# Last block of a Fourier mixing layer: order of the last splits and of the partial mix

## The chip, the cores and the metric

The kernel runs on the eight cores of one Trainium2 chip, each with half of the rows of one image. The metric is the time of one execution in microseconds on the device, that of the slowest core.

## What is computed

The layer takes x (4 images, 512 channels, 128x128) to the frequency domain, runs a two-layer network over the channels of the kept modes (8 groups of 64 channels, 64 x 33 modes), goes back, mixes the channels with a 512x512 matrix and adds x:

```python
Z = jnp.fft.rfft2(x, axes=(-2, -1), norm='ortho')
...
hr, hi = _complex_linear(Zr, Zi, w1_real, w1_imag, b1_real, b1_imag)
hr = jax.nn.gelu(hr, approximate=False)
hi = jax.nn.gelu(hi, approximate=False)
yr, yi = _complex_linear(hr, hi, w2_real, w2_imag, b2_real, b2_imag)
yr = _softshrink(yr, LAM)
yi = _softshrink(yi, LAM)
...
Zr_out = jnp.where(mask, yr, Zr)
Zi_out = jnp.where(mask, yi, Zi)
...
y = jnp.fft.irfft2(Zr_out + 1j * Zi_out, s=(h, w), axes=(-2, -1), norm='ortho')
y = jnp.einsum('oc,bchw->bohw', fuse_w, y)
return x + y
```

The mask is set over the first 64 of 128 row frequencies and the first 33 of 65 column frequencies. The kernel brings in the modes outside the mask with no transform of their own: it writes the result as x plus the transform of the change in the kept modes (d = new mode - old mode), and mixes u = x + change.

## The kernel before, in words

**Blocks and jobs.** The 512 channels are four blocks of 128 (cb = 0 to 3). A list JOBS, written by forward_jobs, holds the work of all blocks in the order in which TensorE does it. A job is (stage, j, cb):

- s1: transform along the row of 8 channels of x (16 jobs per block); s2: along the column (5 jobs); l1, l2: the two layers of the network on 352 modes (6 jobs each). VectorE subtracts the old modes behind l2 (L606, L608), after ScalarE's shrink passes (L533).
- t: transposes of the changed modes into PSUM, copied into the tile V, half by ScalarE (L541, L542) and half by VectorE (L631, L632); t(0) and t(1) fill the first 16 columns of V, t(2) and t(3) the next 16, t(4), which is VectorE's alone, the last.
- i1: the back transform along the column of 8 columns of V (4 jobs). The result is split into a rounded half, E_hi (ScalarE, L551), and the rest, E_lo (VectorE, L616). i1(0) and i1(1) need t(0) and t(1); i1(2) and i1(3) need t(3). i0 is the same for the last column.
- SyncE spills E_hi and E_lo to memory (L262) and loads them back turned as et (L266).
- i2: the back transform along the row of one piece (m, k), tile m of four rows and channel block k. VectorE forms u from it (L589, L593), ScalarE raises u_hi from u (L498), GpSimd takes the rest, u_lo (L698).
- mix: output block o gets three matmuls for each k, u_hi and u_lo against fuse_hi and u_hi against fuse_lo (L379 to L381).

**The order in the last block.** Blocks 0 to 2 are spilled early, so pieces with k < 3 can be done before block 3 is through. The list AHEAD holds the seven pieces that are done inside JOBS: (0,0), (0,1), (0,2), (1,0), (1,1), (0,3), (1,2). At the end of the last block TensorE does t(0), t(1), l2(4), l2(5), i1(0), i1(1), t(2), t(3), t(4), i1(2), i1(3), i0, then mix job 0 (output blocks 0 and 1 of tile 0 over k = 0 to 2: 18 matmuls), four i2 jobs, mix job 1 (output blocks 2 and 3, 18 matmuls). Behind JOBS comes the steady loop (L474 to L488): over the 16 tiles m, and in each over the output blocks o, piece (m + 1, o) and the mix of (m, o).

**What sets the order.** Every engine goes through JOBS in the list's order. PSUM has four slots of two banks, which slots() hands out in turn; a job waits until the evacuation of the slot's last user is done (BEFORE). A mix job keeps its slot. The two slots that are left (I2_SLOTS) serve the pieces of the steady loop. SyncE's queue behind JOBS: spill all of i1(0) and i1(1); spill the first 8 rows (head) of i1(2) and i1(3); wait for these spills; load et for (0, 3) and (1, 3); spill the other rows; load (2, 3); then the loads, stores and x tiles of the loop. Ahead of the steady loop TensorE waits until both I2_SLOTS are free, so until u of all seven early pieces is formed. ScalarE raises u_hi of (0, 2) behind E_hi of i1(2).

Of the kernel before, what the change touches and what calls it, by code (L numbers as in the profile page):

```python
# [57 lines left out]

AHEAD = [(0, k) for k in range(FIRST)] + [(1, 0), (1, 1), (0, CB - 1), (1, 2)]
PIECES = AHEAD + [(m, k) for m in range(TILES) for k in range(CB) if (m, k) not in AHEAD]
TURN = {piece: n for n, piece in enumerate(PIECES)}

# [1 line left out]
def forward_jobs():  # L66

    last = CB - 1
    jobs = [("s1", j, 0) for j in range(S1_JOBS)]

    def last_rows_back(cb):
        return [("i1", 3, cb), ("i0", 0, cb)]

    for cb in range(CB):
        next_s1 = iter([("s1", j, cb + 1) for j in range(S1_JOBS)] if cb < last else [])

        def some_s1(n=1):
            return [job for _, job in zip(range(n), next_s1)]

        for stage, j in MLP_ORDER:
            if cb == last and (stage, j) in I2_BEFORE:
                jobs.append(("i2", I2_BEFORE.index((stage, j)), cb))
            if (stage, j) in S1_PAIR_BEFORE:
                jobs += some_s1(2)
            jobs.append((stage, j, cb))
            if cb == last and (stage, j) == ("s2", 0):  # L90
                jobs += last_rows_back(cb - 1)
        if cb < last:
            jobs += [("i1", 0, cb), ("i1", 1, cb), ("t", 2, cb), ("t", 3, cb), ("t", 4, cb)]
            jobs += some_s1(S1_JOBS) + [("i1", 2, cb)] + (last_rows_back(cb) if cb < last - 1 else [])
        else:
            jobs += [("i1", 0, cb), ("i1", 1, cb), ("t", 2, cb), ("t", 3, cb), ("t", 4, cb), ("i1", 2, cb)] + last_rows_back(cb)
            jobs += [("mix", 0, cb)] + [("i2", j, cb) for j in range(FIRST, len(AHEAD))] + [("mix", 1, cb)]
    return jobs

def slots():

    free, slot_of, before, user = [0, 1, 2, 3], [], [], {}
    for n, (stage, _, _) in enumerate(JOBS):
        slot = free.pop(0)
        if stage != "mix":
            free.append(slot)
        slot_of.append(slot)  # L110
        before.append(user.get(slot))
        user[slot] = n
    return slot_of, before, free

JOBS = forward_jobs()
SLOT, BEFORE, I2_SLOTS = slots()
DONE = {job: n + 1 for n, job in enumerate(JOBS)}

def spectral_mix(nc, xw, xp, mlp, bias, fuse_t, const, out, spill):
# [9 lines left out]
    with ExitStack() as ctx:  # L131
# [215 lines left out]
        def _(pe):  # L347
            mm = nc.tensor.matmul

            def taken(stage, j, cb):  # L350

                n = j + 1
                counts = {"s1": {"b_act": n, "b_dve": n}, "s2": {"z_act": n, "z_dve": n}, "l1": {"h_act": n}, "l2": {"y_act": n},
                          "t": {"v_act": min(n, T_JOBS - 1), "v_dve": n}, "i0": {"e0_act": n}, "i1": {"e_dve": n}, "i2": {"u_ready": n}, "mix": {}}[stage]
                return {name: cb * PER[name] + v for name, v in counts.items()}

            def inverse_w(m, k):

                turn = TURN[m, k]
                if turn == 0:  # L360
                    pe.wait_ge(g_ready, 1)
                if m < 2 and k < FIRST - 1:
                    pe.wait_ge(et_early_in[m], (FIRST - 1) * 16)
                elif m < 2 and k < FIRST:
                    pe.wait_ge(et_third_in[m], 16)
                elif m < ETB and k < FIRST:
                    pe.wait_ge(et_early_in[m], FIRST * 16)
                else:
                    pe.wait_ge(et_in[m % ETB], et_loads(m) * 16)
                if turn >= len(AHEAD) + 2:  # L370
                    pe.wait_ge(u_ready, turn - 1)
                for h in range(TH):
                    last = mm(i2_out(m, k)[:, h, :, :], et[m % ETB][:, h, k * P:(k + 1) * P], g_parts[:, :, :], start=True, stop=True)  # L373
                return last
# [12 lines left out]
            def forward_job(n, stage, j, cb):  # L387
# [18 lines left out]
                elif stage == "s2":  # L406

                    wait_for(taken("s1", S1_JOBS - 1, cb))
                    if j == 0 and cb == 0:
                        pe.wait_ge(const_in, 16)  # L410
                    for i in range(min(8, KW - 8 * j)):
                        kw = 8 * j + i
                        o = bank(n, i // 4)[:, (i % 4) * P:(i % 4 + 1) * P]
                        real_only = kw == KN
                        last = mm(o, Bw[:, cb % 2, kw, :], f_hr, start=True, stop=real_only)  # L415
                        if not real_only:
                            last = mm(o, Bw[:, cb % 2, KW + kw, :], f_hi, start=False, stop=True)  # L417
                elif stage in ("l1", "l2"):

                    if stage == "l1":  # L420
                        layer, src = 0, modes[:, :, j * LN:(j + 1) * LN]
                        wait_for(taken("s2", ((j + 1) * LN - 1) // KH // 8, cb))
                    else:
                        layer, src = 2, hid[:, j % 2, :, :]
                        wait_for(taken("l1", j, cb))
                    if j == 0:
                        pe.wait_ge(wneg_ready, cb + 1)
                    for i in range(2):
                        last = mm(bank(n, i)[:, 0:LN], mlp_w[:, cb % 2, layer + i, :], src[:, i, :], start=True, stop=True)  # L429
                elif stage == "t":  # L430

                    wait_for({})
                    if j % 2 == 0:
                        pe.wait_ge(d_ready, cb * L_JOBS - (-min(16 * (j // 2 + 1), KW) * KH // LN))
                    cols = [(j % 2, 16 * (j // 2) + 2 * i) for i in range(8)] if j < T_JOBS - 1 else [(0, KW - 2), (1, KW - 2)]
                    for i, (g, kw) in enumerate(cols):
                        last = nc.tensor.transpose(bank(n, i // 4)[:, (i % 4) * P:(i % 4 + 1) * P],  # L437
                                                   modes[:, g, kw * KH:(kw + 2) * KH], ident)
                elif stage == "i0":

                    wait_for(taken("t", T_JOBS - 1, cb))
                    last = mm(bank(n, 0)[:, 0:P], V[:, KN, :], g_h, start=True, stop=True)
                elif stage == "i2":

                    wait_for({})
                    last = inverse_w(*PIECES[j])
                elif stage == "mix":

                    wait_for({})
                    if j == 0:  # L450
                        pe.wait_ge(fuse_hi_ready, 1)
                        pe.wait_ge(fuse_lo_ready, 1)
                    for k in range(FIRST):
                        parts_ready(0, k)
                    for o in (2 * j, 2 * j + 1):
                        for k in range(FIRST):
                            last = mix(0, o, k)
                else:

                    kw0 = 2 * I1_KW * j  # L460
                    wait_for(taken("t", 2 * (kw0 // 16) + 1, cb))
                    for i in range(2):
                        last = mm(bank(n, i), g_h, V[:, kw0 + i * I1_KW:kw0 + (i + 1) * I1_KW, :], start=True, stop=True)  # L463
# [3 lines left out]
            for n, job in enumerate(JOBS):  # L467
                forward_job(n, *job)

            for slot in I2_SLOTS:  # L470
                n = max(n for n in range(len(JOBS)) if SLOT[n] == slot)
                for name, v in taken(*JOBS[n]).items():
                    pe.wait_ge(evac[name], v)
            for m in range(TILES):  # L474
                for o in range(CB):
                    if m + 1 < TILES and (m + 1, o) not in AHEAD:
# [14 lines left out]
        def _(act):  # L491
# [6 lines left out]
                copy(u_hi[m % 2][:, k, :], u[m % 2][:, k, :], ACT.Copy).then_inc(uhi_ready, 1)  # L498

            def forward_job(n, stage, j, cb):  # L500
                if stage == "mix":
                    return
                if stage == "i2":

# [41 lines left out]
                else:  # L546
# [2 lines left out]
                        spilled_modes(act, s - EB)  # L549
                    both = ps[:, 2 * SLOT[n]:2 * SLOT[n] + 2, :].rearrange("p a (m c) -> p (a m) c", c=P)  # L550
                    copy(E_hi[:, s % EB, :, :], both, ACT.Copy).then_inc(evac["e_act"], 1)  # L551
                    if (j, cb) == (2, CB - 1):
                        raise_u(0, FIRST - 1)

            for n, job in enumerate(JOBS):
                if job == ("s1", S1_JOBS - 1, 0):
                    act.wait_ge(const_in, 16)
                    copy(g_parts[:, 0, :], g_w, ACT.Copy).then_inc(g_hi_ready, 1)
                if job == ("s2", 0, 2):
                    act.wait_ge(fuse_in, 16)  # L560
                    copy(fuse_hi[:, :, :], fuse_raw[:, :, :], ACT.Copy).then_inc(fuse_hi_ready, 1)
# [5 lines left out]
        def _(dve):  # L567
# [25 lines left out]
                nc.vector.tensor_tensor(rows, i2_out(m, k)[:, :, 1, :], rows, ALU.add).then_inc(u_ready, 1)  # L593

            def forward_job(n, stage, j, cb):
                if stage in ("i0", "mix", "l1"):
                    return
                if stage == "i2":
                    form_u(*PIECES[j], ahead=True)
# [35 lines left out]
                        copy(v[0:64], d[:, 0:2, 0, :])  # L635
                        copy(v[64:128], d[:, 0:2, 1, :]).then_inc(evac["v_dve"], 1)

            for n, job in enumerate(JOBS):
                if job == ("s2", 0, 0):
                    dve.wait_ge(g_hi_ready, 1)  # L640
                    nc.vector.tensor_tensor(g_parts[:, 1, :], g_w, g_parts[:, 0, :].bitcast(fp32), ALU.subtract).then_inc(g_ready, 1)
# [111 lines left out]
```

## Time and profile before

| | us |
|---|---|
| median of three runs | 503.42 (486.19 to 524.29) |
| profiled execution | 487.14 |
| its span, slowest core | 485.4 |
| TensorE busy in the span | 448.0 (92%) |
| VectorE, ScalarE, GpSimd busy | 292.4, 191.2, 93.2 |

The profile is of one execution on its slowest core. The span runs from the core's first to its last instruction; the execution's time has a little around it.
### The profile page before, as it was taken

What the parts mean: (1) busy time and instruction counts of PE and PEld (TensorE: products, weight loads), DVE (VectorE), ACT (ScalarE), POOL (GpSimd) and SP (SyncE); (2) the same over time, 40 slices, a digit from 0 to 9 for tenths busy, and PEclk for the clock granted to TensorE, in tenths of its full rate; (3) what the DMA queues carried; (4) which work ended last, traced back from release to release, by engine and by line L of the source; (5) the groups of instructions that cost most, each with busy time, mean ns of one, the idle gap of its engine ahead of it and who ended that gap; (6) DMA issues with size and microseconds to landing.
All of it is one profiled execution on the core that took longest, in us unless ns stands there. A gap on an engine that the chain in (4) does not pass through costs nothing.

```text
span 485.4 us, 9811 instructions; the slowest of 8 cores (480.9 to 485.4 us)
## 1 busy us (share of the span) xinstructions
PE 448.0 (92%) x3992; PEld 365.7 (75%) x3992; DVE 292.4 (60%) x594; ACT 191.2 (39%) x368; POOL 93.2 (19%) x93
## 2 busy tenths in 40 slices
PE   2569999899998999989996889999999999999996
PEld 2569888578785887758763568888888888888885
DVE  0222356743567445684588487777777777777762
ACT  1122567735677456774696222221222122112210
POOL 2000000100001000000020154334433443344330
PEclk9997999999999999999999999999999999999999
DMA  7999148895455945867214479777777776765113
GB/s 205 325 342 322 57 146 256 291 290 197 150 214 198 337 184 168 274 259 259 59 49 174 101 232 286 270 241 245 251 261 258 235 255 219 241 218 221 72 59 130
DMA packets 49563, 103.76 MB, mean 214 GB/s; under 512 B 3056, under 2 KB 35824, under 8 KB 41584
## 3 DMA queue, kind: packets, MB, share of 16 engines
q1 hardware_dynamic: 49072, 102.08, 62.8%
q0 software_dynamic: 448, 1.06, 0.9%
q8 instruction: 32, 0.52, 0.5%
q14 instruction: 11, 0.09, 0.1%
HBM read 69.58 MB, written 33.55 MB: 212 GB/s over the span
## 4 chain that ended last, share of the span: by engine, by line
PE 77%; DVE 9%; DMA 6%; ACT 3%; issue 3%; POOL 1%; SPq 1%; DVEq 0%; POOLq 0%
PE ps L379 12%; PE ps L381 12%; PE ps L380 12%; PE ps L429 10%; PE ps L404 10%; PE ps L415 6%; PE ps L417 6%; PE ps L373 6%; DMA xbuf<-xw 6%; PE ps L463 3%; DVE E_lo L616 2%; ACT shrunk L533 2%; DVE modes L606 2%; PE ps L437 1%; DVE V L631 1%
## 5 line engine op out<-in xcount | busy, mean ns | idle before, releaser
L379 PE MATMUL ps<-u_hi,fuse_hi 128*128 128x512 f32 x256 | 101.0, 395 | 2.9 <-POOL u_lo L698 1.9
L380 PE MATMUL ps<-u_lo,fuse_hi 128*128 128x512 f32 x256 | 100.8, 394 | 0.0
L381 PE MATMUL ps<-u_hi,fuse_lo 128*128 128x512 f32 x256 | 100.7, 394 | 0.0
L404 PE MATMUL ps<-cst,xbuf 128*64 128x66 f32 x2048 | 73.3, 234 | 20.0 <-DMA xbuf<-xw 15.9
L404 PEld LDWEIGHTS ps<-cst,xbuf 128*64 128x64 f32 x2048 | 68.5, 147 | 28.0 <-issue 21.8
L698 POOL TENSOR_TENSOR u_lo<-fuse_raw,u_hi 128x512 fp32r<-128x512 f32 x32 | 41.7, 1305 | 108.6 <-ACT u_hi L498 96.0
L379 PEld LDWEIGHTS ps<-u_hi,fuse_hi 128*128 128x128 f32 x256 | 48.2, 188 | 12.1 <-issue 2.5
L381 PEld LDWEIGHTS ps<-u_hi,fuse_lo 128*128 128x128 f32 x256 | 48.2, 188 | 10.8
L380 PEld LDWEIGHTS ps<-u_lo,fuse_hi 128*128 128x128 f32 x256 | 48.2, 188 | 8.4
L498 ACT ACTIVATE u_hi<-modes 128x512 fp32r<-128x512 f32 x32 | 20.2, 632 | 87.0 <-DVE modes L593 87.0
L698 POOL TENSOR_TENSOR u_lo<-modes,u_hi 128x512 fp32r<-128x512 f32 x32 | 41.2, 1288 | 67.3 <-ACT u_hi L498 52.6
L415 PE MATMUL ps<-cst,Bw 128*128 128x128 f32 x264 | 51.3, 276 | 0.3
L589 DVE SCALAR_TENSOR_TENSOR modes<-ps,e,xbuf 128x128 f32<-128x128 f32 x128 | 36.0, 344 | 24.1 <-PE ps L373 24.1
L417 PE MATMUL ps<-cst,Bw 128*128 128x128 f32 x256 | 49.5, 274 | 0.0
L498 ACT ACTIVATE u_hi<-fuse_raw 128x512 fp32r<-128x512 f32 x32 | 20.2, 632 | 73.2 <-DVE fuse_raw L593 73.2
L621 DVE COPY Bw<-ps 128x264 f32<-128x264 f32 x64 | 25.9, 428 | 37.1 <-PE ps L404 36.7
L606 DVE TENSOR_TENSOR modes<-shrunk,modes 128x704 f32<-128x704 f32 x24 | 21.4, 892 | 44.2 <-ACT shrunk L533 44.2
L589 DVE SCALAR_TENSOR_TENSOR fuse_raw<-ps,e,xbuf 128x128 f32<-128x128 f32 x128 | 36.0, 344 | 19.3 <-PE ps L373 18.5
L533 ACT ACTIVATE shrunk<-ps,shrink_b 128x352 f32<-128x352 f32 x96 | 44.9, 560 | 5.7 <-PE ps L429 5.2
L373 PEld LDWEIGHTS ps<-g_parts,et 128*128 128x128 f32 x256 | 38.9, 188 | 6.5 <-issue 0.9
L415 PEld LDWEIGHTS ps<-cst,Bw 128*128 128x128 f32 x264 | 40.9, 191 | 3.7 <-DVE E_lo L616 0.5
L373 PE MATMUL ps<-g_parts,et 128*128 128x256 f32 x256 | 41.4, 285 | 0.8 <-DMA et<-spill 0.7
(49 smaller groups left out, 519.8 us busy)
## 6 DMA issues: line engine op xcount, KB each, us to landing
xbuf<-xw SPq DMA_DIRECT2D x31, 1024.0 KB, 8.5
et<-spill SPq DMA_DIRECT2D x64, 256.0 KB, 5.2
xbuf<-xp SPq DMA_DIRECT2D x16, 1024.0 KB, 9.1
out<-ot_even SPq DMA_DIRECT2D x8, 1024.0 KB, 6.9
spill<-E_hi SPq DMA_DIRECT2D x14, 512.0 KB, 4.5
spill<-E_lo SPq DMA_DIRECT2D x14, 512.0 KB, 4.7
out<-modes SPq DMA_DIRECT2D x7, 1024.0 KB, 7.0
xbuf<-xw SPq DMA_DIRECT2D x2, 512.0 KB, 8.0
```

What stands on the lines that cost most here:

```text
L373: last = mm(i2_out(m, k)[:, h, :, :], et[m % ETB][:, h, k * P:(k + 1) * P], g_parts[:, :, :], start=True, stop=True)
L379: mm(mix_out(o), w_hi, u_hi[m % 2][:, k, :], start=(k == 0), stop=False)
L380: mm(mix_out(o), w_hi, u_lo[m % 2][:, k, :], start=False, stop=False)
L381: return mm(mix_out(o), w_lo, u_hi[m % 2][:, k, :], start=False, stop=(k == CB - 1))
L404: last = mm(bank(n, i // 4)[h0:h0 + H // 2, (i % 4) * SN:(i % 4 + 1) * SN], xc[:, q % XB, c0 + i, h0:h0 + H // 2], f_w, start=True, stop=True)
L415: last = mm(o, Bw[:, cb % 2, kw, :], f_hr, start=True, stop=real_only)
L417: last = mm(o, Bw[:, cb % 2, KW + kw, :], f_hi, start=False, stop=True)
L429: last = mm(bank(n, i)[:, 0:LN], mlp_w[:, cb % 2, layer + i, :], src[:, i, :], start=True, stop=True)
L498: copy(u_hi[m % 2][:, k, :], u[m % 2][:, k, :], ACT.Copy).then_inc(uhi_ready, 1)
L533: last = copy(shrunk[:, j % 2, sign, i, :], bank(n, i)[:, 0:LN], ACT.Relu, scale=1.0 - 2 * sign, bias=shrink_b[:, sign, i:i + 1])
L589: last = nc.vector.scalar_tensor_tensor(rows[:, h, :], i2_out(m, k)[:, h, 0, :], e0[:, k, m * TH + h:m * TH + h + 1], x_in_tile[:, h, :], ...
L698: nc.gpsimd.tensor_tensor(u_lo[m % 2][:, k, :], u[m % 2][:, k, :], u_hi[m % 2][:, k, :].bitcast(fp32), ALU.subtract).then_inc(ulo_ready, 1)
```

## The change

In the last block, and only there: u_hi of (0, 2) is raised ahead of t(0)'s copies on ScalarE; on ScalarE and VectorE the copies of t(2) and t(3) into V stand ahead of the split of i1(1) (the list COPIES, which only these two engines follow); the first half of mix job 0 stands between t(3) and t(4) on TensorE, its second half (mix_next 0) behind i1(3); i0 follows that, then piece (1, 0), then the first half of mix job 1, then piece (0, 3), the second half, (1, 1) and (1, 2). AHEAD is (0,0), (0,1), (0,2), (1,0), (0,3), (1,1), (1,2). The slots are handed out in another order behind t(3), so mix 0 takes the slot of i1(0). The wait ahead of the steady loop is gone; instead each of its first two pieces waits for the last user of its own slot.

```diff
-AHEAD = [(0, k) for k in range(FIRST)] + [(1, 0), (1, 1), (0, CB - 1), (1, 2)]
+AHEAD = [(0, k) for k in range(FIRST)] + [(1, 0), (0, CB - 1), (1, 1), (1, 2)]
...
-            jobs += [("i1", 0, cb), ("i1", 1, cb), ("t", 2, cb), ("t", 3, cb), ("t", 4, cb), ("i1", 2, cb)] + last_rows_back(cb)
-            jobs += [("mix", 0, cb)] + [("i2", j, cb) for j in range(FIRST, len(AHEAD))] + [("mix", 1, cb)]
+            jobs += [("i1", 0, cb), ("i1", 1, cb), ("t", 2, cb), ("t", 3, cb), ("mix", 0, cb), ("t", 4, cb), ("i1", 2, cb), ("i1", 3, cb)]
+            jobs += [("mix_next", 0, cb), ("i0", 0, cb), ("i2", FIRST, cb), ("mix", 1, cb), ("i2", FIRST + 1, cb), ("mix_next", 1, cb)]
+            jobs += [("i2", j, cb) for j in range(FIRST + 2, len(AHEAD))]
...
-    for n, (stage, _, _) in enumerate(JOBS):
+    for n, (stage, j, cb) in enumerate(JOBS):
+        if stage == "mix_next":
+            slot_of.append(None)
+            before.append(None)
+            continue
...
+        if (stage, j, cb) == ("t", 3, CB - 1):
+            free = [free[0], free[2], free[3], free[1]]
...
+COPIES = list(JOBS)
+COPIES.remove(("i1", 1, CB - 1))
+COPIES.insert(COPIES.index(("t", 3, CB - 1)) + 1, ("i1", 1, CB - 1))
...
                 if turn >= len(AHEAD) + 2:
                     pe.wait_ge(u_ready, turn - 1)
+                elif turn >= len(AHEAD):
+                    user = max(n for n in range(len(JOBS)) if SLOT[n] == I2_SLOTS[turn - len(AHEAD)])
+                    for name, v in taken(*JOBS[user]).items():
+                        pe.wait_ge(evac[name], v)
...
+                elif stage == "mix_next":
+                    for k in range(FIRST):
+                        last = mix(0, 2 * j + 1, k)
...
-                    for o in (2 * j, 2 * j + 1):
-                        for k in range(FIRST):
-                            last = mix(0, o, k)
+                    for k in range(FIRST):
+                        last = mix(0, 2 * j, k)
...
-            for slot in I2_SLOTS:
-                n = max(n for n in range(len(JOBS)) if SLOT[n] == slot)
-                for name, v in taken(*JOBS[n]).items():
-                    pe.wait_ge(evac[name], v)
...
-                    if (j, cb) == (2, CB - 1):
-                        raise_u(0, FIRST - 1)
-
-            for n, job in enumerate(JOBS):
+
+            for job in COPIES:
+                n = JOBS.index(job)
...
+                if job == ("t", 0, CB - 1):
+                    raise_u(0, FIRST - 1)
...
-            for n, job in enumerate(JOBS):
+            for job in COPIES:
+                n = JOBS.index(job)
```

The order of the instructions shows it at three places. TensorE before, from l2(4) and l2(5) of the last block (`hid`, mlp_w) to the first mix matmuls; `V, cst` are the i1 jobs and `cst, modes` the transposes:

```order
L429 MATMUL ps<-hid,mlp_w 128x352 x4
L463 MATMUL ps<-V,cst 128x512 x4
L437 MATMUL ps<-cst,modes 128x128 x18
L463 MATMUL ps<-V,cst 128x512 x4
L442 MATMUL ps<-cst,V 128x128
L379 MATMUL ps<-u_hi,fuse_hi 128x512
L380 MATMUL ps<-u_lo,fuse_hi 128x512
L381 MATMUL ps<-u_hi,fuse_lo 128x512
```

And in the change, from the same jobs on:

```order
L446 MATMUL ps<-hid,mlp_w 128x352 x4
L482 MATMUL ps<-V,cst 128x512 x4
L454 MATMUL ps<-cst,modes 128x128 x16
L396 MATMUL ps<-u_hi,fuse_hi 128x512
L397 MATMUL ps<-u_lo,fuse_hi 128x512
L398 MATMUL ps<-u_hi,fuse_lo 128x512
```

The mix has moved up between t(3) and the two transposes of t(4), which stand behind its ninth matmul, ahead of i1(2).

VectorE before, from the last two subtractions to the last splits (`E_lo` is a split, `V` a copy of a t job):

```order
L608 TENSOR_TENSOR modes<-modes,shrunk 128x2x352
L616 TENSOR_TENSOR E_lo<-ps,E_hi 128x1024 x2
L631 COPY V<-ps 64x8x64
L632 COPY V<-ps 64x8x64
L631 COPY V<-ps 64x8x64
L632 COPY V<-ps 64x8x64
L635 COPY V<-ps 64x128
L636 COPY V<-ps 64x128
L616 TENSOR_TENSOR E_lo<-ps,E_hi 128x1024 x2
```

In the change:

```order
L624 TENSOR_TENSOR modes<-modes,shrunk 128x2x352
L632 TENSOR_TENSOR E_lo<-ps,E_hi 128x1024
L647 COPY V<-ps 64x8x64
L648 COPY V<-ps 64x8x64
L647 COPY V<-ps 64x8x64
L648 COPY V<-ps 64x8x64
L632 TENSOR_TENSOR E_lo<-ps,E_hi 128x1024
L651 COPY V<-ps 64x128
L652 COPY V<-ps 64x128
L632 TENSOR_TENSOR E_lo<-ps,E_hi 128x1024 x2
```

One of the two splits has moved from ahead of the four V copies to behind them.

ScalarE before, from the shrink passes of l2(4) and l2(5) to i0's copy (`u_hi` is a raise, here of (0, 2)):

```order
L533 ACTIVATE shrunk<-ps,shrink_b 128x352 x8
L551 ACTIVATE E_hi<-ps 128x1024 x2
L541 ACTIVATE V<-ps 64x8x64
L542 ACTIVATE V<-ps 64x8x64
L541 ACTIVATE V<-ps 64x8x64
L542 ACTIVATE V<-ps 64x8x64
L551 ACTIVATE E_hi<-ps 128x1024
L498 ACTIVATE u_hi<-fuse_raw 128x512
L551 ACTIVATE E_hi<-ps 128x1024
L545 ACTIVATE e<-ps 128x64
```

In the change, from the raise on:

```order
L513 ACTIVATE u_hi<-fuse_raw 128x512
L556 ACTIVATE V<-ps 64x8x64
L557 ACTIVATE V<-ps 64x8x64
L556 ACTIVATE V<-ps 64x8x64
L557 ACTIVATE V<-ps 64x8x64
L548 ACTIVATE shrunk<-ps,shrink_b 128x352 x8
L566 ACTIVATE E_hi<-ps 128x1024
L556 ACTIVATE V<-ps 64x8x64
L557 ACTIVATE V<-ps 64x8x64
L556 ACTIVATE V<-ps 64x8x64
L557 ACTIVATE V<-ps 64x8x64
L566 ACTIVATE E_hi<-ps 128x1024 x3
```

The raise has moved ahead of the V copies of t(0) and t(1), and the second E_hi behind those of t(2) and t(3).

## Rows read from the trace of the kernel before

**Rows 1.** The page's head.

```profile
span 485.4 us, 9811 instructions; the slowest of 8 cores (480.9 to 485.4 us)
```

**Rows 2.** Busy time by stage, core 6: length, engines' busy us, PEclk, DMA share, GB/s.

```profile
262.00:272.00 10.00, 5.90 (x12) 2.71 (x13) 5.12 (x8) 3.91 (x7) 1.27 (x1) 0.83 0.44 157
...
303.00:480.00 177.00, 177.00 (x868) 148.85 (x867) 127.25 (x314) 32.86 (x52) 67.08 (x53) 1.00 0.63 215
```

**Rows 3.** Timeline of TensorE, core 6: start, busy us, instruction, [idle before, releaser].

```profile
255.78 3.67 PE L463 MATMUL ps<-V,cst 128*128 128x512 f32 x8 [1.29 <-DVE V L632]
259.76 2.16 PE L437 MATMUL ps<-cst,modes 128*128 128x128 f32 x18 [0.30 <-DVE modes L608]
265.01 5.37 PE L463 MATMUL ps<-V,cst 128*128 128x512 f32 x8 [3.10 <-DVE V L632]
...
271.69 0.47 PE L379 MATMUL ps<-u_hi,fuse_hi 128*128 128x512 f32 x1 [1.08 <-POOL u_lo L698]
...
275.89 1.10 PE L373 MATMUL ps<-g_parts,et 128*128 128x256 f32 x8
277.71 1.51 PE L373 MATMUL ps<-g_parts,et 128*128 128x256 f32 x8 [0.71 <-DMA et<-spill]
280.23 0.50 PE L379 MATMUL ps<-u_hi,fuse_hi 128*128 128x512 f32 x1 [1.02 <-DVE modes L593]
...
286.54 0.63 PE L373 MATMUL ps<-g_parts,et 128*128 128x256 f32 x4
...
291.22 0.47 PE L379 MATMUL ps<-u_hi,fuse_hi 128*128 128x512 f32 x1 [0.82 <-POOL u_lo L698]
```

**Rows 4.** The same, i1(2) and i1(3) on core 1, then on core 7.

```profile
262.39 6.70 PE L463 MATMUL ps<-V,cst 128*128 128x512 f32 x8 [3.09 <-DVE V L632]
...
262.23 3.67 PE L463 MATMUL ps<-V,cst 128*128 128x512 f32 x8 [3.09 <-DVE V L632]
```

**Rows 5.** Timeline of VectorE, core 6.

```profile
259.64 2.35 DVE L616 TENSOR_TENSOR E_lo<-ps,E_hi 128x1024 fp32r<-128x1024 f32 x2
...
264.17 0.69 DVE L632 COPY V<-ps 64x512 f32<-64x512 f32 x1
...
271.47 1.22 DVE L616 TENSOR_TENSOR E_lo<-ps,E_hi 128x1024 fp32r<-128x1024 f32 x1 [0.54 <-ACT E_hi L551]
276.57 1.13 DVE L589 SCALAR_TENSOR_TENSOR modes<-ps,e,xbuf 128x128 f32<-128x128 f32 x4 [3.87 <-PE ps L373]
...
278.33 1.12 DVE L589 SCALAR_TENSOR_TENSOR modes<-ps,e,xbuf 128x128 f32<-128x128 f32 x4
...
283.00 0.69 DVE L593 TENSOR_TENSOR modes<-ps,modes 128x512 f32<-128x512 f32 x1
285.36 1.38 DVE L653 TENSOR_TENSOR ot_even<-ps,xbuf 128x512 f32<-128x512 f32 x2 [1.67 <-PE ps L381]
287.21 1.13 DVE L589 SCALAR_TENSOR_TENSOR modes<-ps,e,xbuf 128x128 f32<-128x128 f32 x4 [0.47 <-PE ps L373]
```

**Rows 6.** Timeline of ScalarE, core 6.

```profile
254.10 3.66 ACT L533 ACTIVATE shrunk<-ps,shrink_b 128x352 f32<-128x352 f32 x8
...
269.58 0.62 ACT L498 ACTIVATE u_hi<-fuse_raw 128x512 fp32r<-128x512 f32 x1
```

**Rows 7.** Timeline of SyncE's queue, core 6.

```profile
274.69 0.94 SPq L266 DMA_DIRECT2D et<-spill  x2
```

**Rows 8.** DMA issues, core 6, 250 to 310 us: count, KB each, median us to landing.

```profile
spill<-E_lo SPq DMA_DIRECT2D x2, 512.0 KB, 3.7
```

**Rows 9.** Timeline of TensorE, input stage: core 1, then core 6.

```profile
17.02 2.09 PE L404 MATMUL ps<-cst,xbuf 128*64 128x66 f32 x64 [2.42 <-DMA xbuf<-xw]
...
22.05 3.10 PE L404 MATMUL ps<-cst,xbuf 128*64 128x66 f32 x64 [1.95 <-DMA xbuf<-xw]
```

**Rows 10.** Busy time and granted clock around these: core 1, then core 6.

```profile
17.02:19.10 2.08, 2.08 (x64) 1.94 (x64) 0.43 (x1) 0.39 (x1) 1.11 (x4) 1.00 0.97 339
...
23.00:24.00 1.00, 1.00 (x23) 1.00 (x22) 0.43 (x1) 0.39 (x1) 0.00 (x0) 0.50 1.09 319
```

More of the change, by code:

```diff
@@ L353, in taken @@
                 counts = {"s1": {"b_act": n, "b_dve": n}, "s2": {"z_act": n, "z_dve": n}, "l1": {"h_act": n}, "l2": {"y_act": n},
-                          "t": {"v_act": min(n, T_JOBS - 1), "v_dve": n}, "i0": {"e0_act": n}, "i1": {"e_dve": n}, "i2": {"u_ready": n}, "mix": {}}[stage]
+                          "t": {"v_act": min(n, T_JOBS - 1), "v_dve": n}, "i0": {"e0_act": n}, "i1": {"e_dve": n}, "i2": {"u_ready": n}, "mix": {}, "mix_next": {}}[stage]
                 return {name: cb * PER[name] + v for name, v in counts.items()}
@@ L500, in forward_job @@
             def forward_job(n, stage, j, cb):
-                if stage == "mix":
+                if stage in ("mix", "mix_next"):
                     return
@@ L595, in forward_job @@
             def forward_job(n, stage, j, cb):
-                if stage in ("i0", "mix", "l1"):
+                if stage in ("i0", "mix", "mix_next", "l1"):
                     return
```

## The prediction

> **What bounds the kernel now.** I read the page first, then the busy time by stage, then the timeline of each engine where the stages change over, and last the clock of the other cores. The profiled execution took 487.14 us, 1.74 us more than its span of 485.4 us [rows 1], which is the slowest core's (core 6), and all times below are that core's unless another is named. The median of the runs shown, 503.42 us, stands 16.28 us above this execution (they reach from 486.19 to 524.29); the trace holds nothing of that surplus, so the sum is made against 487.14 and forecasts an execution of that kind.
>
> From 303 us to 480 us TensorE is busy 177.00 of 177.00 us; between 262 and 272 us it is busy 5.90 of 10 [rows 2]. So after the change-over TensorE alone sets the end, and what the change can win is what TensorE loses between the first i1 job of the last block (255.78 us) and its last wait (291.22 us). Rows 3 name these losses: 1.29 and 3.10 us for V, 0.30 us for the last shrink, 1.08 us for u_lo of piece (0, 2), 0.71 us for the spilled modes of piece (0, 3), 1.02 us for u of (1, 1), 0.82 us for u_lo of (1, 3): 8.32 us [rows 3]. Beside them, the clock: behind the 3.10 us wait, which itself follows transposes, the granted clock is 0.83 over 262 to 272 us [rows 2] and the eight passes of i1(2) and i1(3) take 5.37 us against 3.67 us for the same eight at 255.78 [rows 3]: 1.70 us. That is uneven over the cores: core 1 took 6.70 us for them, core 7 3.67 us, behind the same 3.09 us wait [rows 4]. Even if all of it went, 10.0 us or 2.1% would be won.
>
> **The change, step by step, on core 6.**
>
> *u_hi of (0, 2) is raised ahead of t(0).* ScalarE's eight shrink passes run to 257.76 us with no idle time ahead of them, and VectorE's last subtraction and t(2) hang on these [rows 3, 6]. One raise is 0.62 us [rows 6], so t(2) starts at 259.76 + 0.62 = 260.38. What it buys: u_lo follows its raise by 2.1 us (269.58 to 271.69) [rows 3, 6], so it is there long before the first mix, which waited 1.08 us for it.
>
> *V ahead of the second split.* Before, VectorE forms two E_lo (2.35 us from 259.64) and only then copies V, from 261.99 to 264.86 [rows 5]. Now one E_lo (1.18 us) stands ahead: 260.24 + 1.2 = 261.44, by when t(2) is done (eight of eighteen transposes of 2.16 us from 260.38: 261.4). The four copies take the same 2.87 us: 264.3. i1(2), which needs them, could start at 264.4 instead of 265.01. The step wins little by itself, because the raise has used up half of it.
>
> *The first part of the mix and t(4) in the gap.* TensorE is through t(3) at about 262.3. Nine mix matmuls follow (27 take from 280.23 to 286.54, so 0.234 us each [rows 3], 2.1 us): 264.4; two transposes: 264.6. Here i1(2) starts, with V there. The 3.10 us wait is gone, TensorE has worked all the time since 260.38, and I take the full clock: the pair ends at 264.6 + 3.67 = 268.3, not at 270.38. Of these 2.1 us 1.7 are the clock's and 0.4 V's. The new order makes i1(3) wait for E_lo(1) (PSUM slot): E_hi(1) now follows the V copies on ScalarE. The two halves of E took 2.31 us behind i1(3) (270.38 to 272.69) [rows 3, 5], so with copies that end between 263.9 and 264.3 E_lo(1) ends between 266.2 and 266.6, and i1(3) wants it at 266.3: a cost of 0 to 0.3 us. I take 0, as both engines have the copies done in this time.
>
> *The spill of the last modes.* E_lo(3) ended at 272.69, the loads that must follow its spill were issued at 274.69, and (0, 3) started at 277.71, 5.02 us behind E_lo(3) [rows 3, 5, 7]. Nothing in the change shortens this: 268.3 + 2.3 + 5.0 = 275.6. Between 268.1 and 275.6 TensorE now has the second mix part (2.1), i0 (0.3), piece (1, 0) (0.5) and the third part (2.1): 5.0 us. **A wait of 2.5 us for the spilled modes is left; it takes the place of the 0.71 us one.** What is queued behind it on TensorE is the fourth part and (1, 1), which need nothing from it but stand behind it.
>
> *From (0, 3) to the steady loop.* VectorE starts on a piece 0.68 us behind its first matmul (276.57 against 275.89, the piece ahead), and 4.01 us after VectorE starts, the mix can read both halves (287.21 to 291.22) [rows 3, 5]. So the mix of (0, 3) can start at 275.6 + 4.7 = 280.3; TensorE has the fourth part and two pieces until then (to 279.2) and waits 1.1 us. Three parts of that mix: 282.4, where piece (1, 3) starts (before: 286.54). VectorE, though, forms (1, 1) from 278.9 and (1, 2) behind it, 1.76 us each (276.57 to 278.33), to 282.4, and two finishing additions (1.38 us) stand ahead of (1, 3) in its order [rows 5]: 283.8. With 4.01 us the mix of (1, 3) starts at **287.8, against 291.22: 3.4 us earlier**. Without VectorE in the way it would be 282.4 + 4.7 = 287.1, 4.1 us.
>
> *The slot waits.* Piece (1, 3) waited for u of all seven early pieces ahead of the whole loop; in the trace that was over at 283.7 and cost nothing. In the new order u of (1, 2) comes at 282.4 and the mix is ready at 280.3, so the old form would cost 2.1 us; the new one costs nothing. The swap of (0, 3) and (1, 1) gives up 0.5 us of work that would fill the 2.5 us wait, but puts (0, 3) first on VectorE.
>
> Behind 291.22 TensorE never waits, and its loads and stores are released by its own progress, so the rest moves as a whole. Sum: 485.4 - 3.4 = 482.0 us of span, 487.14 - 3.4 = **483.7 us**.
>
> **Rivals.**
>
> *The clock falls in the new wait.* For it: cores 1 and 6 lost clock behind the 3.1 us wait [rows 3, 4], and in the input stage core 6 ran at 0.50 (1.2 GHz) at 23 us, behind a wait of only 1.95 us. Against it: core 1 waited 2.42 us in the same stage and kept 1.00 (2.4 GHz) through the next burst [rows 9, 10]. The price: at i1 the loss was 1.70 to 3.03 us [rows 3, 4], but 1.1 us of it falls into the wait for u_lo of (0, 3), and 0.5 us at least comes through that piece's own passes: 0.5 to 1.9 us, so 484.2 to 485.6. The Trainium skill (TensorE: Matmul & The Clock Gate, "HAM oscillation — how this bites in real kernels") tells of a kernel in which each burst of matmuls that follows a wait for a transfer starts at half clock; by that rule this rival would be the forecast. Core 1's row speaks against it here, core 6's for it. Chance 0.13.
>
> *The clock falls at i1(2) all the same.* t(2) and t(3) are still transposes behind a wait (0.9 us now), and only 2.1 us of mix stand between them and i1(2). Then 1.70 to 3.03 us of the gain are not won: 485.4 to 486.7. Chance 0.10.
>
> *VectorE is not in the way of (1, 3).* The finishing additions fall elsewhere, and 4.1 us are won: 483.0. Chance 0.07.
>
> *Slower than before: the spill of the second split.* E_lo(1) now ends at 266.2 instead of 261.99, and SyncE lets no load of (0, 3) go before that 512 KB spill has landed. It took 3.7 us [rows 8], which gives 269.9, and the last spill is back at 272.6. From 6.4 us on it would decide, and from 6.4 + 3.4 = 9.8 us on the kernel is slower than before (10.5 us: 487.8). Against it: the stretch behind 266 us moves little else. Chance 0.04.
>
> **How the numbers follow.** The forecast has 0.64, with 482.3 to 485.2 as its own range (a few tenths for i1(3), 0.95 us between the lowest run, 486.19, and the profiled one, each way). The range of all reaches below to the fourth case's 483.0 less 2 us, since the cores of one execution end 4.5 us apart [rows 1] and the slowest need not be as late again, and above to 486.7 plus about 1.8 for the slow side: 481.0 to 488.5. Measurement tells 2% from no change, 9.7 us: faster by that needs nearly all of the 10.0 us (0.03), slower by it has no mechanism here (0.03), so within 2% has 0.94.
>
> **What would show it.** In the profile after: t(2) 0.6 us later behind the l2 jobs; no wait of TensorE ahead of i1(2) and its eight passes in 3.7 us; E_lo(3) to (0, 3) still 5.0 us, with TensorE waiting 2 to 3 us for et there; a wait of about 1 us for u_lo of (0, 3) and of 1 to 2 us for u_lo of (1, 3); from the first i1 job to the mix of (1, 3) 32 us instead of 35.4; no wait behind. The forecast is wrong if the clock is below 1.00 behind 260 us, if (0, 3) comes more than 7.5 us behind i1(3), or if waits appear in the steady loop.

## The result, and the profile after

The changed kernel took 492.77 us, the median of twelve runs (484.10 to 543.37), against 494.93 us for twelve runs of the kernel before (486.18 to 524.29). In half of these runs of the changed kernel two or four cores of one die show a lower mean clock (499 us and more), as in part of the runs of before, which moves both medians; compared without them the ratio is **0.9961, 95% interval 0.9944 to 0.9978**: 1.9 us of about 487 are won, where 3.4 us were forecast. The profiled execution took 484.79 us, with core 4 the slowest:

```profile
span 483.0 us, 9811 instructions; the slowest of 8 cores (477.5 to 483.0 us)
```

Of the 2.4 us by which this span is shorter than the one before (485.4 us), 1.42 us are chance: core 4 reaches the first i1 job of the last block at 254.36 us, core 6 of the kernel before reached it at 255.78 [rows 3]. The one edit ahead of that job, the raise, makes nothing earlier there, and the cores of one execution reach it up to 3 us apart (251.31 to 254.36 us here, 252.78 to 255.78 before).

The timeline of TensorE on core 4, which answers to [rows 3] (L482 are the i1 jobs, L454 the transposes, L390 the i2 pieces, L396 a mix):

```profile
254.36 3.67 PE L482 MATMUL ps<-V,cst 128*128 128x512 f32 x8 [1.29 <-DVE V L648]
258.87 1.94 PE L454 MATMUL ps<-cst,modes 128*128 128x128 f32 x16 [0.84 <-DVE modes L624]
...
262.99 3.74 PE L482 MATMUL ps<-V,cst 128*128 128x512 f32 x8
...
274.00 0.72 PE L390 MATMUL ps<-g_parts,et 128*128 128x256 f32 x4 [2.44 <-DMA et<-spill]
...
278.02 1.25 PE L390 MATMUL ps<-g_parts,et 128*128 128x256 f32 x8
...
287.57 0.47 PE L396 MATMUL ps<-u_hi,fuse_hi 128*128 128x512 f32 x1 [1.98 <-POOL u_lo L715]
...
288.35 0.81 PE L390 MATMUL ps<-g_parts,et 128*128 128x256 f32 x4
```

The 3.10 us wait for V is gone and i1(2) and i1(3) take 3.74 us, at full clock; the wait for the spilled modes is 2.44 us, as forecast. But from (0, 3) to the pieces behind the fourth mix part 4.02 us pass, not 2.6, and there is no wait left for u_lo of (0, 3). The same rows of core 0 show what was forecast:

```profile
273.26 0.70 PE L390 MATMUL ps<-g_parts,et 128*128 128x256 f32 x4 [2.41 <-DMA et<-spill]
...
275.86 1.10 PE L390 MATMUL ps<-g_parts,et 128*128 128x256 f32 x8
...
278.01 0.47 PE L396 MATMUL ps<-u_hi,fuse_hi 128*128 128x512 f32 x1 [1.05 <-POOL u_lo L715]
...
285.26 0.47 PE L396 MATMUL ps<-u_hi,fuse_hi 128*128 128x512 f32 x1 [1.23 <-POOL u_lo L715]
```

The busy time by stretch of core 0, then of core 4, says why (the third number from the end is the granted clock):

```profile
270.00:280.00 10.00, 6.53 (x34) 5.21 (x33) 5.89 (x16) 1.90 (x3) 3.39 (x3) 1.00 0.71 236
280.00:293.00 13.00, 11.77 (x62) 9.76 (x61) 10.82 (x27) 3.16 (x5) 6.01 (x6) 1.00 0.85 226
...
270.00:280.00 10.00, 7.56 (x32) 6.06 (x31) 4.29 (x13) 1.26 (x2) 2.54 (x2) 0.83 0.72 238
280.00:293.00 13.00, 10.91 (x45) 8.32 (x44) 10.67 (x26) 3.16 (x5) 6.33 (x5) 0.87 0.88 237
```

On core 4 the granted clock falls to 0.50 twice: behind the wait for the spilled modes, and once more behind the wait for u_lo of (1, 3). Such a drop is called a fall from here on. The first happened on five of the eight cores (2, 3, 4, 6, 7), the second on four of these. To compare cores that start the last block at different times, I count from the first i1 job of the block to the core's end. The kernel before: 227.9 us on core 7, which kept its clock at i1(2), and 229.3 to 230.4 on the others. The changed kernel: 225.5 to 225.7 us on cores 0, 1 and 5, 226.8 on core 2 with one fall, 228.4 to 228.8 on the four with two. The first part, to the mix of (1, 3), is 31.6 to 31.8 us without a fall and 33.0 to 33.4 with one; the rest is 193.8 to 194.1 and 195.4. So each fall costs about 1.5 us, and the slowest core has two of them.

### The profile page after: what moved, and what is told of

The parts are those of the page before. It is cut to its first block, busy times and chain, and to the rows that moved or that the text cites. A ratio compares the mean times of both kernels' runs of the same rounds, so it can differ in the third digit from the quotient of the medians.

```text
span 483.0 us, 9811 instructions; the slowest of 8 cores (477.5 to 483.0 us)
## 1 busy us (share of the span) xinstructions
PE 447.3 (93%) x3992; PEld 365.4 (76%) x3992; DVE 292.6 (61%) x594; ACT 191.5 (40%) x368; POOL 93.4 (19%) x93
## 4 chain that ended last, share of the span: by engine, by line
PE 78%; DVE 8%; DMA 7%; ACT 3%; issue 2%; POOL 1%; SPq 0%; DVEq 0%; POOLq 0%
PE ps L396 12%; PE ps L398 12%; PE ps L397 12%; PE ps L446 10%; PE ps L421 9%; DMA xbuf<-xw 6%; PE ps L432 6%; PE ps L434 6%; PE ps L390 6%; PE ps L482 3%; DVE E_lo L632 2%; ACT shrunk L548 2%; DVE modes L622 2%; PE ps L454 2%; DVE modes L624 1%
## 5 line engine op out<-in xcount | busy, mean ns | idle before, releaser
L396 PE MATMUL ps<-u_hi,fuse_hi 128*128 128x512 f32 x256 | 102.5, 401 | 2.0 <-POOL u_lo L715 2.0
L398 PE MATMUL ps<-u_hi,fuse_lo 128*128 128x512 f32 x256 | 101.9, 398 | 0.0
L421 PE MATMUL ps<-cst,xbuf 128*64 128x66 f32 x2048 | 71.7, 231 | 18.9 <-DMA xbuf<-xw 17.8
L421 PEld LDWEIGHTS ps<-cst,xbuf 128*64 128x64 f32 x2048 | 67.0, 144 | 26.9 <-issue 17.4
L396 PEld LDWEIGHTS ps<-u_hi,fuse_hi 128*128 128x128 f32 x256 | 48.9, 191 | 11.2 <-issue 2.9
L390 PEld LDWEIGHTS ps<-g_parts,et 128*128 128x128 f32 x256 | 39.2, 190 | 8.7 <-issue 3.4
L390 PE MATMUL ps<-g_parts,et 128*128 128x256 f32 x256 | 41.8, 286 | 2.6 <-DMA et<-spill 2.4
```

The costliest lines, as they stand in the source:

```text
L396: mm(mix_out(o), w_hi, u_hi[m % 2][:, k, :], start=(k == 0), stop=False)
L398: return mm(mix_out(o), w_lo, u_hi[m % 2][:, k, :], start=False, stop=(k == CB - 1))
L421: last = mm(bank(n, i // 4)[h0:h0 + H // 2, (i % 4) * SN:(i % 4 + 1) * SN], xc[:, q % XB, c0 + i, h0:h0 + H // 2], f_w, start=True, stop=True)
```

## The experiments

Nine variants of the changed kernel and one of the kernel before were timed against the kernel before. "To the end" is the count just named, from the first i1 job of the last block to the core's end, as a mean over the eight cores of the profiled execution with its range; a core with a fall is one whose clock fell in that stretch.

| run | ratio (95%) | to the end, us | cores with a fall |
|---|---|---|---|
| kernel before | 1 | 229.5 (227.9 to 230.4) | 7 |
| changed kernel | 0.9961 (0.9944 to 0.9978) | 227.3 (225.5 to 228.8) | 5 |
| e1_fill | 0.9922 (0.9906 to 0.9938) | 225.6 (225.3 to 226.0) | 0 |
| e2_vback | 0.9991 (0.9976 to 1.0006) | 228.9 (226.9 to 229.9) | 6 |
| e3_raise_t2 | 0.9956 (0.9940 to 0.9972) | 226.9 (225.0 to 229.8) | 6 |
| e4_before_fill | 0.9987 (0.9975 to 0.9999) | 228.3 (227.7 to 229.6) | 2 |
| e5_oldwait | 1.0020 (0.9998 to 1.0042) | 229.6 (228.5 to 230.9) | 8 |
| e6_swapback | 0.9939 (0.9915 to 0.9962) | 227.0 (226.2 to 227.8) | 8 |
| e7_early | none (too few runs) | 225.4 (224.8 to 226.3) | 8 |
| e8_early_raise | 0.9911 (0.9878 to 0.9944) | 225.1 (224.6 to 226.0) | 8 |
| e9_raise_fill | 0.9911 (0.9883 to 0.9940) | 225.0 (224.8 to 225.3) | 0 |
| e10_early_raise_fill | 0.9892 (0.9856 to 0.9927) | 223.1 (223.0 to 223.2) | 0 |

My theory was that the wait for the spilled modes costs little by itself, and that the half clock behind it took back most of what was missing. The rival was that the wait, and so the transfer, is the cost, and the clock a bystander.

**e1_fill: work in the new wait.**

```diff
                     wait_for({})
+                    if PIECES[j] == (0, CB - 1):
+                        for h in 4 * list(range(TH)):
+                            mm(i2_out(0, CB - 1)[:, h, :, :], et[1][:, h, 0:P], g_parts[:, :, :], start=True, stop=True)
                     last = inverse_w(*PIECES[j])
```

> The changed kernel with four extra copies of a back transform (16 matmuls, about 1.9 us) on TensorE ahead of piece (0, 3), written into that piece's own PSUM slot and overwritten by it; the output is the same. Clock theory (in the changed kernel the clock falls to 0.50 behind the 2.4 us wait for the spilled modes on five of eight cores, which costs 1.4 us there and on four of these 1.4 us more behind the next waits): the clock stays 1.00 on all cores, the first i1 job to the last wait for u_lo takes 31.7 us on every core (33.1 to 33.4 on the five before), the rest 193.8 us, and the slowest core ends 1.5 to 2.8 us earlier, ratio to the kernel before about 0.991 (the changed kernel: 0.996). Rival, the wait itself is the cost, through the transfer, and the clock falls for another reason: the same spans as the changed kernel, ratio 0.996.

TensorE's timeline on the slowest core, 2 (L465 are the extra matmuls):

```profile
272.15 2.00 PE L465 MATMUL ps<-g_parts,et 128*128 128x256 f32 x16
...
274.75 0.74 PE L390 MATMUL ps<-g_parts,et 128*128 128x256 f32 x4 [0.59 <-DMA et<-spill]
...
279.53 0.47 PE L396 MATMUL ps<-u_hi,fuse_hi 128*128 128x512 f32 x1 [1.05 <-POOL u_lo L718]
...
286.79 0.47 PE L396 MATMUL ps<-u_hi,fuse_hi 128*128 128x512 f32 x1 [1.24 <-POOL u_lo L718]
```

Its busy time and granted clock in the two stretches shown above for the changed kernel:

```profile
270.00:280.00 10.00, 8.36 (x51) 7.20 (x50) 5.54 (x16) 1.36 (x4) 2.56 (x2) 1.00 0.75 238
280.00:293.00 13.00, 11.77 (x59) 9.68 (x59) 11.43 (x30) 3.13 (x5) 6.45 (x5) 1.00 0.73 181
```

(0, 3) starts 19.65 us behind the first i1 job, as in the changed kernel (19.64 on core 4), so the transfer's time is untouched and the rival is refuted. No core loses clock from 270 us to 293 us, the second fall is gone with the first, and every core ends 225.3 to 226.0 us behind the first i1 job, as cores 0, 1 and 5 of the changed kernel did (225.5 to 225.7). The gain is 3.8 us with the clock held and 1.9 us without, so half of it was lost to the clock.

**e2_vback: the V order undone.**

```diff
-COPIES.remove(("i1", 1, CB - 1))
-COPIES.insert(COPIES.index(("t", 3, CB - 1)) + 1, ("i1", 1, CB - 1))
```

> The changed kernel with one part undone: the copies of t(2) and t(3) into V stand behind the split of i1(1) again on ScalarE and VectorE. Theory (with the mix in the gap, V decides when i1(2) starts, and E_lo(3), the spill and (0, 3) follow): i1(2) starts 1.0 us later (TensorE waits about 1 us for V), (0, 3) and the end too, 1.0 us over the changed kernel, ratio to the kernel before about 0.998. Rival, the V order is worth nothing, since the gap is filled: within 0.2 us of the changed kernel.

Core 7, the slowest:

```profile
264.73 3.67 PE L480 MATMUL ps<-V,cst 128*128 128x512 f32 x8 [1.00 <-DVE V L646]
```

As the theory said: a 1.00 us wait for V, and on cores without a fall 226.9 us to the end (cores 2 and 5) against 225.6: 1.3 us. Without the V order the gain of the change is 0.1%, and its interval includes no gain at all; six cores lose clock here and five in the changed kernel, so the 1.3 us of the cores without a fall are the cleaner figure.

**e3_raise_t2: the raise of (0, 2) later.**

```diff
-                if job == ("t", 0, CB - 1):
+                if job == ("t", 2, CB - 1):
                     raise_u(0, FIRST - 1)
```

> The changed kernel with u_hi of (0, 2) raised ahead of t(2)'s copies on ScalarE instead of ahead of t(0)'s, where ScalarE is idle for 2.2 us. Theory (the early raise delays the shrink passes, the subtraction and t(2) by 0.62 us): TensorE's wait ahead of t(2) falls from 0.83 to 0.3 us, and all that follows comes 0.5 to 0.6 us earlier, ratio about 0.995. Rival, the delay is taken up by a later wait: the same time as the changed kernel.

Core 0, which kept its clock:

```profile
259.82 1.94 PE L454 MATMUL ps<-cst,modes 128*128 128x128 f32 x16 [0.31 <-DVE modes L624]
...
286.96 0.47 PE L396 MATMUL ps<-u_hi,fuse_hi 128*128 128x512 f32 x1 [1.25 <-POOL u_lo L715]
```

The wait ahead of t(2) is back at 0.31 us, and the mix of (1, 3) starts 31.1 us behind the first i1 job, not 31.7. On the cores without a fall (0 and 4) the 0.5 us are won; the ratio can't tell this run from the changed kernel, as six cores lose clock.

**e4_before_fill: the kernel before with work in its wait for V.**

```diff
                     kw0 = 2 * I1_KW * j
+                    if (j, cb) == (2, CB - 1):
+                        wait_for({})
+                        for i in (0, 1, 0):
+                            mm(bank(n, i), g_h, V[:, i * I1_KW:(i + 1) * I1_KW, :], start=True, stop=True)
                     wait_for(taken("t", 2 * (kw0 // 16) + 1, cb))
```

> The kernel before with three extra matmuls of i1's kind (six passes, 2.6 us at full clock) on TensorE in its 3.1 us wait for V, written into i1(2)'s own PSUM slot and overwritten by it; the output is the same. Clock theory: the eight passes of i1(2) and i1(3) take 3.7 us on all cores (5.1 to 6.7 on seven of eight before), and the slowest core ends 1.4 to 1.7 us earlier, ratio about 0.997, as much as the whole change. Rival, the clock falls whatever TensorE does there: passes and time as in the kernel before.

Core 3:

```profile
263.25 3.67 PE L467 MATMUL ps<-V,cst 128*128 128x512 f32 x8
```

i1(2) and i1(3) take 3.67 us on all eight cores, and six cores end 227.7 to 228.0 us behind the first i1 job, as core 7 of the kernel before did. On two, 3 and 4, the clock now falls 23 us behind the first i1 job, in the mix behind the 1.02 us wait for u, and they end 1.6 us later than the six. So the clock's part of what the 3.10 us wait cost is shown core by core, but the ratio gives 0.6 us, not the 1.4 to 1.7 expected. In the profiled execution the slowest core, 3, is one of the two; whether the same holds in the other executions is not shown.

**e5_oldwait: one wait for all early pieces again.**

```diff
-                elif turn >= len(AHEAD):
-                    user = max(n for n in range(len(JOBS)) if SLOT[n] == I2_SLOTS[turn - len(AHEAD)])
-                    for name, v in taken(*JOBS[user]).items():
-                        pe.wait_ge(evac[name], v)
...
+            for slot in I2_SLOTS:
+                n = max(n for n in range(len(JOBS)) if SLOT[n] == slot)
+                for name, v in taken(*JOBS[n]).items():
+                    pe.wait_ge(evac[name], v)
             for m in range(TILES):
```

> The changed kernel with the old slot wait: TensorE waits ahead of the whole steady loop until u of all seven early pieces is formed, instead of each of the first two pieces for its own slot. Theory (in the new order u of (1, 2) is formed about 2 us behind the point at which the mix of (0, 3) is ready): the wait ahead of that mix grows from 1.05 to 3.1 us, the first i1 job to the last wait takes 33.5 us where the clock holds instead of 31.7 us, and the clock falls more often behind the longer wait; 1.9 us or more over the changed kernel, ratio 1.000 or above. Rival, the slot wait is over early, as it was in the kernel before: same as the changed kernel, 0.996.

Core 1:

```profile
280.86 0.47 PE L392 MATMUL ps<-u_hi,fuse_hi 128*128 128x512 f32 x1 [3.29 <-DVE modes L609]
```

The wait ahead of the mix of (0, 3) is 3.2 to 3.3 us on all cores and every core loses clock at least once. Without the narrower slot wait the whole change is worth nothing.

**e6_swapback and e7_early: the waits moved about.** The first puts (1, 1) ahead of (0, 3) again (the first two lines below), the second also makes (1, 3) an early piece, done behind (1, 2) (the last line). In the second, and in the two runs built on it, SyncE's later loads also wait for that early job, as (1, 3) is no longer a piece of the loop; that edit is not shown.

```diff
-AHEAD = [(0, k) for k in range(FIRST)] + [(1, 0), (0, CB - 1), (1, 1), (1, 2)]
+AHEAD = [(0, k) for k in range(FIRST)] + [(1, 0), (1, 1), (0, CB - 1), (1, 2)]
...
+AHEAD = [(0, k) for k in range(FIRST)] + [(1, 0), (1, 1), (0, CB - 1), (1, 2), (1, CB - 1)]
```

> The changed kernel with (1, 1) ahead of (0, 3) again, so (1, 1) and the last mix part fill the wait for the spilled modes, and (0, 3) and (1, 2) follow. Theory (the chain from E_lo(3) over spill, load, (0, 3) and its u_lo sets the mix of (0, 3); TensorE's waiting is only moved about): the 2.4 us wait for et is gone or below 0.3 us, (0, 3) still starts 19.6 us behind the first i1 job, and one wait of about 4 us stands ahead of its mix, which starts at 24.3 us as before; the last wait for u_lo falls by 0.5 us or more, as VectorE has only (1, 2) between. The clock then falls behind the 4 us wait on most cores: 0 to 1.5 us over the changed kernel. Rival, filling the wait wins its 2.4 us: ratio 0.991.

> The order of the run before this one, and piece (1, 3) as an eighth early piece, behind (1, 2) and ahead of the mix of (0, 3). Theory: (1, 3) takes the slot of (0, 3) once u of that is formed (about 22.4 us behind the first i1 job), so the 4 us wait falls into two of about 1.6 us, and VectorE has (1, 3) behind it 2 us earlier than in the changed kernel; the last wait for u_lo, 1.2 to 2.0 us, is gone, and from 24.3 us on TensorE doesn't wait. Where the clock holds that is 1.2 us under the changed kernel's best cores; ratio 0.990 to 0.993, as the clock may fall in the two waits. Rival, the last wait comes back elsewhere (out_ready, slots): 0.996.

e6_swapback, core 7:

```profile
274.75 1.15 PE L390 MATMUL ps<-g_parts,et 128*128 128x256 f32 x8
279.49 0.47 PE L396 MATMUL ps<-u_hi,fuse_hi 128*128 128x512 f32 x1 [3.58 <-POOL u_lo L715]
...
287.38 0.47 PE L396 MATMUL ps<-u_hi,fuse_hi 128*128 128x512 f32 x1 [0.31 <-POOL u_lo L715]
```

e7_early, core 6:

```profile
277.80 0.74 PE L394 MATMUL ps<-g_parts,et 128*128 128x256 f32 x4 [1.49 <-DVE fuse_raw L613]
...
279.90 0.47 PE L400 MATMUL ps<-u_hi,fuse_hi 128*128 128x512 f32 x1 [1.36 <-POOL u_lo L719]
```

In e6_swapback (0, 3) starts 19.75 us behind the first i1 job without a wait of its own, and its mix at 24.5 us, as in the changed kernel: the chain through spill, load and u_lo sets that point, and the order on TensorE only moves the wait. The rival, 2.4 us won (0.991), is refuted. The clock falls on all eight cores in or behind the 3.58 us, yet once each, and the last wait is shorter, so the run came out level with the changed kernel or a little below it (the intervals overlap), not above it as I expected. In e7_early the last wait is gone and TensorE waits no more behind 24.5 us; it has no ratio, so it counts by its cores alone. Two waits of 1.49 and 1.36 us with one piece between them were enough to lose the clock on all eight cores.

**e8_early_raise, e9_raise_fill, e10_early_raise_fill: the parts together.** e9_raise_fill is e3_raise_t2 with e1_fill, e8_early_raise is e3_raise_t2 with e7_early, and e10_early_raise_fill adds to the latter matmuls of zeros in its two waits, summed into an output block that is open:

```diff
+                    if PIECES[j] == (1, CB - 1):
+                        pe.wait_ge(zeroed, 1)
+                        for _ in range(3):
+                            mm(mix_out(CB - 1)[:, 0:2 * P], ident, zero[:, :, :].rearrange("p a b -> p (a b)"), start=False, stop=False)
                     wait_for({})
...
                         if o == 0:
+                            for _ in range(2):
+                                mm(mix_out(CB - 1)[:, 0:2 * P], ident, zero[:, :, :].rearrange("p a b -> p (a b)"), start=False, stop=False)
                             parts_ready(0, CB - 1)
```

> The changed kernel with both: the raise of (0, 2) ahead of t(2)'s copies and the extra matmuls ahead of (0, 3). Both were separate gains (about 0.5 us and 1.9 us on the slowest core). Theory, they add: first i1 job to last wait 31.1 us on all cores, no clock below 1.00, ratio 0.991. Rival, the earlier start meets the transfer and the gain is taken up: 0.992.

> The run with (1, 3) as an eighth early piece, and the raise of (0, 2) ahead of t(2)'s copies. Theory: the 0.5 us of the later raise come on top; from the first i1 job to the end 224.5 to 225.8 us on each core (225.0 to 226.3 without it), the clock still falls behind the two 1.4 us waits on most cores; ratio about 0.990.

> The same with extra matmuls of zeros, three in the wait ahead of (1, 3) and two in the wait ahead of the mix of (0, 3), added to an output block that is being summed, so the output is the same. Clock theory (the clock falls because TensorE has nothing to do in and around these waits): the clock stays 1.00 there on most cores, from the first i1 job to the end 223.2 to 223.8 us, ratio 0.987 to 0.988. Rival (matmuls of zeros don't hold the clock, or the rest of the stretch is too thin all the same): as the run beside it, 0.990.

e10_early_raise_fill, core 4, and behind it its busy time and clock:

```profile
276.25 1.46 PE L469 MATMUL ps<-zero,cst 128*128 128x256 f32 x6
277.91 0.74 PE L394 MATMUL ps<-g_parts,et 128*128 128x256 f32 x4 [0.19 <-DVE fuse_raw L619]
278.49 1.02 PE L504 MATMUL ps<-zero,cst 128*128 128x256 f32 x4
280.01 0.47 PE L400 MATMUL ps<-u_hi,fuse_hi 128*128 128x512 f32 x1 [0.51 <-POOL u_lo L725]
```

```profile
270.00:293.00 23.00, 22.30 (x115) 18.33 (x114) 18.12 (x47) 5.29 (x9) 9.39 (x8) 1.00 0.73 201
```

The gains add. e9_raise_fill is 0.5 us per core under e1_fill. e10_early_raise_fill has no fall on any core and 223.1 us to the end, 2.0 us under e8_early_raise, and by this count it is the best version tried: 4.1 us per core below the changed kernel and 6.4 below the kernel before. Its ratio, 0.9892, is the lowest as well (0.987 to 0.988 were expected), but its interval overlaps those of e8_early_raise and e9_raise_fill.

## Why the prediction was wrong

**The level.** The range, 481.0 to 488.5, was put around "an execution of that kind", the profiled one. The time on record is a median over all runs, 492.77 us, and the runs shown ahead (486.19 to 524.29, median 503.42) had already put it 16.28 us above the profiled one. The step that failed is to leave these 16.28 us out of the range because the trace doesn't hold them: it put the time 4.27 us above the range. What makes this surplus stays open. The profiled execution itself, 484.79 us, lies in the forecast's own range of 482.3 to 485.2, in part by luck, since 1.42 us of its distance from the one before come from an earlier start of the last block.

**The size of the gain: the step "a wait of 2.5 us for the spilled modes is left", with all that follows it taken at full clock.** The wait came as forecast (2.29 to 2.64 us), and the fall in it, kept out of the sum as a rival, was given 0.13. It was the usual case: five of eight cores in the changed kernel, six in e2_vback and e3_raise_t2. The prediction's own sign of being wrong, a clock below 1.00 behind 260 us, came with it. The rival's price for the first fall, 0.5 to 1.9 us, holds (1.5 us).

What had no price is the second fall. The slow spell delays (1, 1) and (1, 2), and VectorE comes to (1, 3) later: 27.60 us behind the first i1 job on core 0, 29.22 on core 4.

```profile
281.26 1.12 DVE L605 SCALAR_TENSOR_TENSOR modes<-ps,e,xbuf 128x128 f32<-128x128 f32 x4
...
283.58 1.12 DVE L605 SCALAR_TENSOR_TENSOR modes<-ps,e,xbuf 128x128 f32<-128x128 f32 x4
```

So TensorE's wait for its u_lo grows from 1.25 to 1.98 us, and the clock falls again for another 1.5 us. Over the changed kernel, e2_vback and e3_raise_t2 the longer wait came on all 17 cores with a first fall, and 12 of them fell again; none of the seven cores without a first fall did. No run lengthens the second wait alone, so that its length is the cause is argued, not shown.

What the prediction set against this rival was one burst of core 1 [rows 9, 10]. The trace of the kernel before had more that spoke for it: in its input stage TensorE waited ten times for 2.18 to 2.99 us, and behind four of these waits, on cores 2, 3, 4 and 7, the clock fell. Core 7, its timeline and its busy time and clock:

```profile
28.41 5.56 PE L404 MATMUL ps<-cst,xbuf 128*64 128x66 f32 x128 [2.40 <-DMA xbuf<-xw]
...
28.41:31.41 3.00, 3.00 (x56) 3.00 (x58) 0.43 (x1) 0.39 (x1) 0.00 (x0) 0.52 0.99 341
```

And core 6's wait of "only 1.95 us" stood 2.09 us of work behind one of 2.99 us, so it was not alone. With 4 in 10 on each of eight cores that don't depend on each other, at least one would lose the clock 98 times in 100 (an estimate), and the slowest core sets the time.

The kernel that the Trainium skill tells of (TensorE: Matmul & The Clock Gate, "HAM oscillation — how this bites in real kernels") starts every burst behind a wait for a transfer at half clock, but its waits are given as about 3 to 5 us, longer than the one here, so it does not by itself make the fall the forecast, as the prediction has it. Here 2.29 to 2.64 us were enough on five cores of eight; in e1_fill, with 0.47 to 0.82 us of wait left, on none.

In the sum itself, the work in the gap is counted from 268.1 us, where the pair's end had just been put at 268.3; by the latter 2.3 us of wait are left, not 2.5, and the measured 2.29 to 2.64 us allow both.

**What held**, read on the cores without a fall:

- *The raise ahead of t(0)*: 0.62 us forecast for t(2), 0.53 measured (0.84 against 0.31 us of wait in e3_raise_t2).
- *V and the mix in the gap*: no wait ahead of i1(2), full clock, and 3.74 us for the pair, 0.07 us over the 3.67 of rows 3: i1(3)'s wait for E_lo(1), allowed 0 to 0.3, costs no more than that. "The step wins little by itself" is right against the kernel before, but in the new order V is worth 1.0 us of wait and 1.3 us to the end (e2_vback), since it would be late again.
- *The spill*: on core 4 E_lo(3) ends at 269.06, and (0, 3) follows 4.94 us later (5.02 forecast). The rival of the second split's spill did not come, as it would have made this longer.

```profile
267.83 1.23 DVE L632 TENSOR_TENSOR E_lo<-ps,E_hi 128x1024 fp32r<-128x1024 f32 x1 [0.52 <-ACT E_hi L566]
```

- *From (0, 3) on*: mix of (0, 3) 4.7 us later (4.75 measured on core 0), that of (1, 3) 12.2 us later (12.0), 3.99 us behind VectorE's start on that piece (283.58 to 287.57 on core 4). From the first i1 job 32 us were forecast and 31.7 measured.
- *The slot waits*: 2.1 us forecast for the old form, 2.2 us measured (3.29 against 1.05 us of wait).

So 3.4 us would have been 3.8 to 4.0 with the clock held: 3.8 by e1_fill's ratio of 0.9922, 3.9 by the count to the end (229.5 against 225.6 us). Apart from the clock the sum was right within 0.5 us; it stood on a clock that the new wait takes away on most cores.

## What to carry to other kernels

When a change moves TensorE's idle time from one place to another, ask of each wait that is left what the clock does behind it, and take the slowest of all cores, not one. Here the chain that runs through other engines and a spill was not shortened by reordering TensorE (e6_swapback), but a wait that had to stay could be filled with matmuls whose result is overwritten or zero; that was worth as much again as the whole reordering (1.9 us in e1_fill).

## What the runs showed of the hardware

- Behind waits of the same length, in the same place, some cores lost the clock and some didn't: 2.29 us on core 3 of the changed kernel did, 2.56 us on core 5 did not. What decides between them is not shown.
- Two waits of 1.49 and 1.36 us (core 6) with 0.7 us of work between lost it on eight of eight cores (e7_early); waits of 0.59, 1.05 and 1.24 us with 3.7 us of work and more between them on none (e1_fill, times of core 2).
- Matmuls of zeros in the two waits of e7_early's order held the granted clock at 1.00 on all eight cores (e10_early_raise_fill).
